# Cross-attention values weighted into a transposed output by 32-column groups

### What does this kernel compute?

```python
x = _layernorm(x + attn(x))        # 16 heads of 64, 2 null keys, l2-normed q and k, causal, ALiBi
x = _layernorm(x + xattn(x, ctx))  # 16 heads of 8, 64 context tokens
x = _layernorm(x + ffn(x))         # per core: (x @ W1.T + b1) @ W2.T + b2
...
scores = jnp.einsum('bshd,bthd->bhst', qh, kh) / jnp.sqrt(d)     # xattn
attn = jax.nn.softmax(scores, axis=-1)
ctx = jnp.einsum('bhst,bthd->bshd', attn, vh)
out = ctx.reshape(b, sq, e) @ wo.T + bo
```

### What was edited?

Cross-attention's turned probabilities become the moving operand. The values of a head pair, padded to 32 columns, are stationary; four 32-column groups write four partition ranges of one bank, and two such rounds add up, so that the weighted values come out with channels on partitions. The softmax sums come out in the same layout from equal matmuls with a tile of ones. The value bias is added to the values by a matmul. VectorE takes the reciprocal of the sums and multiplies; the turn and ScalarE's copy are gone. Four small bf16 matmuls stand between the null-key matmuls, and two ahead of them. A layernorm's Newton steps on one unit become `tensor_scalar`. The order of steps on all engines and the table of banks are new.

```diff
 def merged_nulls():
     for c in range(HP):
         mm = pe.matmul(ps('wn', 0)[:, pair], wqT_s[:, c, :], nkT[:, pair], start=True, stop=True)
+        if c % 2 == 0:
+            pe.matmul(ps('wn', 0)[:, SEQ:2 * SEQ], warm[:, 0:P], warm[:, 0:SEQ], start=True, stop=True)
...
+def sum_cross_probs(u):
+    pe.wait_ge(xones_shaped, 3)
+    pe.wait_ge(xpT_copied, 2 * (u + 1))
+    take('xden', u, xden_inverted, u + 1)
+    for e in range(2):
+        for a in range(XHALF // 2):
+            p = 2 * a + e
+            mm = pe.matmul(ps('xden', u)[XM * a:XM * (a + 1), 0:P], xones[:, XM * e:XM * (e + 1)],
+                           xpT[p // 4][:, P * (p % 4):P * (p % 4 + 1)], start=(e == 0), stop=(e == 1))
+    mm.then_inc(xden_done, 1)
...
 def weigh_cross_values(u):
-    for p in range(XHALF):
-        mm = pe.matmul(ps('xpv', u)[:, XW * p:XW * (p + 1)], xpT[p // 4][:, P * (p % 4):P * (p % 4 + 1)],
-                       vexp[b][:, p, :], start=True, stop=True)
+    for e in range(2):
+        for a in range(XHALF // 2):
+            p = 2 * a + e
+            mm = pe.matmul(ps('xpv', u)[XM * a:XM * (a + 1), 0:P],
+                           vexp[b][:, P * e + XM * a:P * e + XM * (a + 1)],
+                           xpT[p // 4][:, P * (p % 4):P * (p % 4 + 1)], start=(e == 0), stop=(e == 1))
...
-def turn_cross_out(u):
-    pe.transpose(ps('xoT', u)[:, 0:P], xo[:, u, :], ident[:]).then_inc(xoT_ready, 1)
...
 # TensorE's list, early
 project_qk(0, 5)
+project_qk(0, 6)
 project_v(0, 0)
-project_qk(0, 6)
-project_v(0, 1)
 project_qk(0, 7)
 turn_null_keys()
-project_v(0, 2)
+keep_warm(2)
 merged_nulls()
 xn_turn(1)
 project_nulls(0)
...
 # VectorE
+def newton_column(y0, v, tmp, res):
+    steps.mark(dve.tensor_scalar(tmp, y0, -0.5, y0, ALU.mult, ALU.mult))
+    steps.wait(dve)
+    steps.mark(dve.tensor_scalar(tmp, v, EPS, tmp, ALU.add, ALU.mult))
+    steps.wait(dve)
+    return dve.tensor_scalar(res, tmp, 1.5, y0, ALU.add, ALU.mult)
...
+def invert_cross_sums(u):
+    dve.wait_ge(xden_done, u + 1)
+    dve.reciprocal(xrden[:], ps('xden', u)[:, 0:P]).then_inc(xden_inverted, 1)
...
 def norm_cross_out(u):
-    steps.mark(dve.reciprocal(den2, pv[:, :, 2 * XD:XV]))
-    steps.wait(dve)
-    dve.tensor_tensor(xo[:, u, :]..., pv[:, :, 0:2 * XD]..., den2..., ALU.mult).then_inc(xo_normed, 1)
+    dve.tensor_tensor(xoT[u % 2][:], ps('xpv', u)[:, 0:P], xrden[:], ALU.mult).then_inc(xoT_normed, 1)
...
 # ScalarE
-def copy_xoT(u):
-    act.activation(xoT[u % 2][:], ps('xoT', u)[:, 0:P], ACT.Identity, bias=xb[:, 2:3]).then_inc(xoT_copied, 1)
```

More of the change, by code:

```diff
@@ L32 @@
 XHALF = XH // 2
-XV = 2 * XD + 2
-XW = 64
+XM = 32
+XSTEP = 144
 INTER = 512
@@ L53 @@
 BANK = {
[L54 to L77, removed]
+    'nkT': '7',
+    'wn': '2',
+    'nullv': '7',
+    'ctx': '23',
+    'ffn': '26',
+    'xnT': '33',
+    'qk': '5164761443764552',
+    'nullraw': '50',
+    'v': '32773434',
+    'qkT': '1470136135621475',
+    'scores': '137615452045315026346501',
+    'probsT': '364406017023374537410215',
+    'pv': '10510232',
+    'pnT': '7432',
+    'y': '6233',
+    'x1T': '4543',
+    'xs': '67401654',
+    'xqT': '7702',
+    'xsT': '02566076',
+    'xpv': '6107',
+    'xden': '4715',
+    'y2': '6204',
+    'x2T': '6426',
+    'h2': '7342',
 }
@@ L216, in program @@
         kexp = [sb(f"kexp{b}", [P, XHALF, CTX]) for b in range(NB)]
-        vexp = [sb(f"vexp{b}", [P, XHALF, XW]) for b in range(NB)]
+        vexp = [sb(f"vexp{b}", [P, 2 * XSTEP + XD]) for b in range(NB)]
+        xones = sb("xones", [P, 2 * 48 + XD])
         xmax = sb("xmax", [P, U, XH])
         xp = [sq[:, XH * CTX * k:XH * CTX * (k + 1)].rearrange("p (h k) -> p h k", k=CTX) for k in range(2)]
-        xrden = sb("xrden", [P, U, XH])
+        xrden = sb("xrden", [P, P])
         xpT = [sb(f"xpT{k}", [P, 512]) for k in range(2)]
-        xo = xn
         xoT = [sb(f"xoT{k}", [P, P]) for k in range(2)]
@@ L440, in context_kv @@
                         mm = pe.matmul(ps('ctx', 1)[CTX * half:CTX * (half + 1), P * b:P * (b + 1)],
-                                       ctxT_s[:, CTX * b:CTX * (b + 1)], xw[:, 2, :], start=True, stop=True)
+                                       ctxT_s[:, CTX * b:CTX * (b + 1)], xw[:, 2, :], start=True, stop=False)
+                        mm = pe.matmul(ps('ctx', 1)[CTX * half:CTX * (half + 1), P * b:P * (b + 1)],
+                                       xb[:, 2:3].broadcast_to([P, CTX]), ident[:], start=False, stop=True)
                 mm.then_inc(kvx_ready, 1)
@@ L658, in _ @@
             project_qk(1, 1)
+            turn_qk(0, 0)
             project_qk(1, 2)
-            turn_qk(0, 0)
+            turn_qk(0, 1)
             project_qk(1, 3)
-            turn_qk(0, 1)
             turn_qk(0, 2)
             turn_qk(0, 3)
+            scores(0, 0)
+            merge_ffn()
             project_qk(1, 4)
-            scores(0, 0)
+            project_qk(1, 5)
+            scores(0, 1)
             turn_qk(0, 4)
-            merge_ffn()
-            project_qk(1, 5)
             turn_qk(0, 5)
-            scores(0, 1)
+            project_v(0, 1)
@@ L687, in _ @@
-            turn_qk(1, 0)
-            turn_probs(0, 3)
+            project_nulls(1)
+            turn_probs(0, 0)
+            turn_qk(0, 7)
+            project_v(0, 2)
+            turn_ffn()
+            context_kv()
+            weigh_values(0, 0)
+            turn_nulls(0)
+            scores(1, 1)
+            scores(1, 2)
+            turn_qk(1, 0)
+            turn_probs(0, 1)
+            turn_probs(0, 2)
+            project_v(0, 3)
+            turn_qk(1, 1)
+            turn_probs(0, 3)
@@ L705, in _ @@
-            context_kv()
-            turn_qk(1, 4)
+            turn_qk(1, 3)
+            turn_qk(1, 4)
+            scores(1, 3)
+            join_heads(0, 0)
+            join_heads(0, 1)
+            turn_probs(1, 0)
             turn_qk(1, 5)
             turn_qk(1, 6)
-            turn_probs(1, 3)
+            turn_probs(1, 1)
             turn_qk(1, 7)
+            turn_probs(1, 2)
+            project_v(1, 1)
             scores(2, 0)
@@ L714, in _ @@
             x1_turn(0)
+            project_v(1, 2)
+            project_v(1, 3)
+            turn_probs(1, 3)
+            turn_probs(1, 4)
             weigh_values(1, 0)
             weigh_values(1, 1)
+            weigh_values(1, 2)
+            weigh_values(1, 3)
+            weigh_values(1, 4)
             turn_nulls(1)
             cross_q(0)
-            turn_probs(1, 4)
             turn_probs(1, 5)
-            weigh_values(1, 2)
-            weigh_values(1, 3)
             turn_probs(1, 6)
+            turn_probs(1, 7)
             cross_scores(0)
-            turn_probs(1, 7)
-            weigh_values(1, 4)
+            scores(2, 3)
+            join_heads(1, 0)
+            scores(3, 0)
+            turn_probs(2, 0)
             weigh_values(1, 5)
@@ L729, in _ @@
             weigh_values(1, 7)
-            scores(2, 3)
-            join_heads(1, 0)
+            turn_probs(2, 1)
+            turn_cross_probs(0, 0)
+            turn_probs(2, 2)
             join_heads(1, 1)
-            turn_cross_probs(0, 0)
-            project_v(1, 3)
-            turn_probs(2, 0)
+            scores(3, 1)
+            turn_probs(2, 3)
             turn_cross_probs(0, 1)
[L737 to L742, removed]
-            weigh_cross_values(0)
[L744 to L749, removed]
+            turn_probs(2, 4)
+            turn_probs(2, 5)
+            weigh_values(2, 0)
+            sum_cross_probs(0)
+            weigh_values(2, 1)
+            weigh_cross_values(0)
             weigh_values(2, 2)
@@ L752, in _ @@
             turn_nulls(2)
-            turn_probs(2, 5)
+            turn_probs(2, 6)
+            x1_turn(1)
             merge_cross_heads(0)
-            turn_cross_probs(1, 0)
-            turn_probs(2, 6)
             turn_probs(2, 7)
-            turn_cross_probs(1, 1)
+            cross_q(1)
             weigh_values(2, 4)
             weigh_values(2, 5)
+            cross_scores(1)
             weigh_values(2, 6)
@@ L765, in _ @@
             turn_probs(3, 0)
+            x2_turn(0)
             turn_probs(3, 1)
-            x2_turn(0)
-            weigh_cross_values(1)
+            turn_cross_probs(1, 0)
+            turn_cross_probs(1, 1)
             feed_forward(0)
             turn_probs(3, 2)
+            weigh_values(3, 0)
             x1_turn(2)
-            weigh_values(3, 0)
+            turn_probs(3, 3)
+            weigh_values(3, 1)
             turn_nulls(3)
             cross_q(2)
-            weigh_values(3, 1)
-            turn_probs(3, 3)
+            sum_cross_probs(1)
             cross_scores(2)
@@ L780, in _ @@
             join_heads(3, 0)
-            turn_cross_out(1)
             join_heads(3, 1)
+            weigh_cross_values(1)
+            keep_warm(2)
+            merge_cross_heads(1)
             turn_cross_probs(2, 0)
[L784 to L787, removed]
             x1_turn(3)
```

(248 more changed lines are left out.)

131 lines of the change are left out of this document (44 added, 87 removed).

### Where does the old version spend its time?

The page is one execution under the profiler, slowest core; times in us unless marked ns, Lnnn a source line. Parts: engine busy times, 40 slices in busy tenths (PEclk is TensorE's granted clock), DMA queues, the critical chain, the costliest instruction groups (busy, mean ns, idle before and its releaser), DMA issues.

```text
span 132.3 us, 2859 instructions; the slowest of 8 cores (127.4 to 132.3 us)
## 1 busy us (share of the span) xinstructions
PE 117.9 (89%) x872; PEld 83.6 (63%) x872; DVE 97.1 (73%) x359; ACT 91.1 (69%) x283; POOL 51.5 (39%) x62
## 2 busy tenths in 40 slices
PE   5967998799999996999999999999999999969930
PEld 2322437336885565688887688979799598447610
DVE  3420699907899999984898895799978676585772
ACT  3205869159999899788999898898874664364321
POOL 0028504705801893589039583074156100200010
PEclk9999999559999999999999999999999999999995
DMA  5699876000000000000000000000000000000000
GB/s 46 124 179 347 262 151 149 13 5 0 2 0 0 0 5 0 0 0 0 7 0 2 0 5 0 0 5 0 2 7 0 20 0 2 5 0 0 20 21 21
DMA packets 5967, 4.64 MB, mean 35 GB/s; under 512 B 1856, under 2 KB 5056, under 8 KB 5952
## 3 DMA queue, kind: packets, MB, share of 16 engines
q1 hardware_dynamic: 5520, 4.26, 13.8%
q10 hardware_dynamic: 432, 0.20, 0.6%
HBM read 4.20 MB, written 0.26 MB: 34 GB/s over the span
## 4 chain that ended last, share of the span: by engine, by line
PE 69%; DVE 15%; DMA 7%; issue 4%; ACT 3%; SPq 1%; ACTq 0%; DVEq 0%
PE ps L474 12%; PE ps L518 8%; DMA wqk<-w_kv 7%; PE ps L545 7%; PE ps L530 6%; PE ps L562 6%; PE ps L500 5%; PE ps L492 5%; PE ps L603 4%; PE ps L585 3%; PE ps L593 2%; DVE xmax L1022 2%; DVE nulld L979 2%; DVE pr_second L971 2%; PE ps L428 1%
## 5 line engine op out<-in xcount | busy, mean ns | idle before, releaser
L474 PE MATMUL ps<-wqk,xnT 128*128 128x512 f32 x32 | 18.4, 694 | 3.1 <-DVE xnT L912 2.2
L1532 POOL TENSOR_TENSOR qk<-qk,rn 128x1024 f32<-128x1024 f32 x8 | 15.1, 1902 | 13.5 <-DVE rn L839 13.4
L1541 POOL TENSOR_TENSOR pr_second<-pr_second,rden 128x512 f32<-128x512 f32 x12 | 12.3, 1039 | 15.0 <-DVE rden L990 15.0
L1267 ACT ACTIVATE qk<-ps 128x512 f32<-128x512 f32 x14 | 8.2, 588 | 10.3 <-PE ps L474 10.3
L1309 ACT ACTIVATE pr_second<-pr_second,nmin 128x256 f32<-128x256 f32 (+1 forms) x32 | 14.1, 447 | 0.3 <-DVE nmin L971 0.3
L518 PE MATMUL ps<-kT,qT 64*128 64x128 f32 (+1 forms) x128 | 13.1, 339 | 0.0
L545 PE MATMUL ps<-pT,val 128*64 128x128 f32 x192 | 12.9, 278 | 0.0
L971 DVE CUSTOM_DVE_ANT_0 pr_second<-ps,alibi,nullmin 128x256 f32<-128x256 f32 (+1 forms) x32 | 11.6, 413 | 0.8 <-PE ps L518 0.8
L474 PEld LDWEIGHTS ps<-wqk,xnT 128*128 128x128 f32 x32 | 6.2, 216 | 9.5 <-issue 6.8
L518 PEld LDWEIGHTS ps<-kT,qT 64*128 64x128 f32 x128 | 9.7, 187 | 3.6 <-issue 2.4
L545 PEld LDWEIGHTS ps<-pT,val 128*64 128x64 f32 x192 | 10.3, 137 | 2.5 <-issue 2.3
(11 more groups left out here) (141 smaller groups left out, 278.6 us busy)
## 6 DMA issues: line engine op xcount, KB each, us to landing
wqk<-w_q SPq DMA_DIRECT2D x2, 256.0 KB, 6.3
wqk<-w_kv SPq DMA_DIRECT2D x2, 256.0 KB, 9.4
wv<-w_kv SPq DMA_DIRECT2D x1, 512.0 KB, 10.4
pr_second<-wqT SPq DMA_DIRECT2D x1, 512.0 KB, 7.4
wo<-wout SPq DMA_DIRECT2D x1, 512.0 KB, 5.0
kT<-w1b SPq DMA_DIRECT2D x1, 258.0 KB, 4.0
xin<-x SPq DMA_DIRECT2D x2, 128.0 KB, 5.5
kT<-w2T SPq DMA_DIRECT2D x1, 256.0 KB, 4.3
```

The lines of the kernel that those rows point to most:

```text
L474: pe.matmul(ps('qk', QK_CHUNKS * n + c)[:], xnT[n][:, tok], wqk[:, col], start=True, stop=True).then_inc(qk_ready, 1)
L1532: pool.tensor_tensor(v, v, rn[:, NT * n + t, H * k:H * (k + 1)].unsqueeze(2).broadcast_to([P, H, DH]), ALU.mult).then_inc(qk_normed, 1)
L1541: pool.tensor_tensor(pr[u][:, hs, :], pr[u][:, hs, :], rden[:, u, hs].unsqueeze(2).broadcast_to([P, heads, P * (t + 1)]), ALU.mult).then_i ...
```

### How long did it take before?

| what | before |
|---|---|
| times, three runs | 134.8, 149.49 and 149.83 us (median 149.49) |
| profiled execution | 134.13 us; span of its slowest core, core 0, 132.3 us |
| spans of the eight cores | 127.4 us (core 1); the others 130.3 to 132.3 |
| busy, core 0, share of the span | PE 89%, DVE 73%, ACT 69%, POOL 39% |
| PE busy from 36 to 95 us, core 0 | 57.63 of 59.00 us |
| PE busy from 95 to 110 us, core 0 | 15.00 of 15.00 us |
| PE busy from 110 to 119 us, core 0 | 7.23 of 9.00 us |
| PE busy from 119 to 132.3 us, core 0 | 7.22 of 13.30 us |
| granted PE clock from 24 to 30 us | core 0 0.55, core 1 1.00, the others 0.61 to 0.81 |
| chain that ended last, by engine | PE 69%, DVE 15%, DMA 7%, issue 4%, ACT 3% |

### What happened to the run time?

The edit saved 3.9% of the run time.

The kernel after takes 129.09, 128.87 and 129.56 us, the kernel before 134.72 and 134.8 us: a ratio of 0.9614, 95% interval 0.9566 to 0.9661, about 5.2 us faster. A fourth execution after, which the ratio leaves out, took 131.17 us: one of its cores, at a mean clock of 0.961, spans 129.3 us. The median of all four is 129.32 us. The profiled execution after took 129.09 us; its cores span 124.7 to 127.2 us, the slowest is core 5.

What follows compares the result with a forecast made beforehand. TensorE was taken to bound about 36 to 110 us, then a serial three-engine chain; -3.1 - 1.8 - 1.5 + 0.6 = -5.8 us on 134.8, with 128.8 us predicted, range 125 to 142.

Steps and rivals of the forecast that it cites:

- TensorE bounds the middle, a serial chain the end: TensorE, busy nearly throughout, bounds about 36 to 110 us; afterwards a serial chain through three engines sets the end.
- four 32-column groups overlap twice as well as two halves: Cross-attention matmuls: four groups halve 0.064 us a record, so a unit takes about 1.0 us instead of 1.97.
- 3.1 us on the TensorE-bound path: Three units, each saving 0.95 us in matmuls plus about 0.1 of the turn's throughput, give about 3.1 us.
- the reciprocal moves beside the values: Tail: the reciprocal runs beside the values' matmuls; counted within the tail's gain of about 1.8 us.
- The tail gains 1.8 us: Last unit's turn and copy (0.34, 0.38 us) go, reciprocal moves, matmuls shorten: about 1.8 us saved.
- counted as nothing: Layernorm's Newton steps: their change was given no effect on the time.
- The wait of 1.59 us stays: Early stretch: TensorE's 1.59 us wait remains, so only half of the possible full-clock saving is counted.
- the fillers are worth half of 2.9 us: Early projections: fillers may hold TensorE's clock; full clock would save 2.9 us, of which 1.5 is counted.
- the moved projections cost 0.6: Early stretch: two value projections moved behind the wait cost up to 1.7 us, counted as 0.6.
- The sum, 5.8 us: Whole kernel: -3.1 - 1.8 - 1.5 + 0.6 = -5.8 us, on the undisturbed 134.8 us.
- The upper part of the range: Whole kernel: upper part of 125 to 142 us, for a median falling on runs with a disturbed die.

Runs made afterwards that it cites:

- the cross-attention alone: Kernel before with only the cross-attention part, old order of all else, old Newton steps, no new fillers, sums in banks 5, 4, 6, 0; ratio 1.0003.
- the early stretch alone: Kernel before with kscale moved ahead of the queries' norms and six bf16 fillers around the null-key matmuls; ratio 0.9694; 131.3, 130.36 and 131.12 us.

### Why was the prediction right or wrong?

The main cause of the gain lies at 20 to 30 us, and the cross-attention's new form gains nothing by itself. In the kernel before, a product of one column (kscale) on VectorE was caught behind GpSimd's normalization and took 1.86 us instead of 0.15; TensorE waited 1.5 us for what stood behind it, and then ran three projections in 5.46 us that take 2.84 at full clock. Moving that product and adding six bf16 fillers between and ahead of the null-key matmuls, in the kernel before and with nothing else of the change, gave a ratio of 0.9694 (0.956 to 0.9827), some 4.1 of the 134.35 us that the kernel before took on that chip. The whole change gave 0.9614 (0.9566 to 0.9661). By these times what the other parts add, 0.8%, lies within the intervals.

Core by core they add more. The median span over all executions is 131.3 us before and 128.0 with the early stretch alone, on one chip, and 125.3 with the whole change, beside 131.1 in the profiled execution before: 3.3 of some 5.8 us. Cores that kept full clock from 21 to 30 us end the last join of self-attention's heads at 104.05 us before (one core), at 104.3 to 105.8 with the early stretch alone (six), at 104.67 with the cross-attention alone (one), and at 101.6 to 102.8 with the whole change (six). So some 2 us come from neither part by itself. On such cores TensorE was busy 57.64 of 59 us from 36 to 95 us before, 56.75 with the cross-attention alone and 58.37 after: the new order of steps, which leaves fewer gaps, is the likely source, but no run changed it alone.

- *TensorE bounds the middle, a serial chain the end; four 32-column groups overlap twice as well as two halves.* The overlap was right: sums and values together took 1.09 us a unit, near the 1.0 that was forecast. That TensorE bounds the middle was concluded from its being busy, and did not hold in the old order, as the next step shows.
- *This gives 3.1 us on the TensorE-bound path.* Here the forecast failed. The cross-attention part alone, in the old order, had a ratio of 1.0003 (0.9954 to 1.0052). The freed time of TensorE became idle time, and VectorE's reciprocals grew from 0.255 to 0.948 us. The forecast took time off the busiest engine and priced nothing that the same step adds on VectorE; "the reciprocal moves beside the values" left out that it grew from 16 columns to 128. The size was off too: the 1.97 us of old matmuls is the third unit's figure, and the first two units, inside the busy stretch, took 1.73 and 1.74, so that about 0.65 could be saved in each and not 0.95. With the new order some of this may have counted; that is open.
- *The tail gains 1.8 us.* Failed: from the end of the last join of heads to the end of the span it took 23.3 us before and 23.1 after. The turn and the copy did go, but little was waiting for them. With the cross-attention alone, in the old order and with the old Newton steps, the tail took 127.7 - 104.67 = 23.0 us, against 127.4 - 104.05 = 23.35 before, on one core each at the same clock. Before, VectorE had spent the turn and the copy on another unit's layernorm and waited only 0.38 us at their end, which was all that their going could save there, while the reciprocal ahead of that work grew by 0.7 us. In the whole change two more things show on the chain: units 2 and 3 arrive together, so that their last turns and Newton iterations run one behind the other, and a Newton step takes 0.213 us instead of 0.158. The chain of the tail after has 15 such steps, 15 * 0.055 = 0.8 us, which were counted as nothing. No run takes these two apart.
- *The wait of 1.59 us stays, the fillers are worth half of 2.9 us, and the moved projections cost 0.6: 0.9 us in all.* Mis-sized, and for a wrong reason. Delaying kscale in the kernel after by two 0.1 us copies brought back the wait (a kscale of 1.79 us) and took 132.1 us against 129.1; the median core took about 4 us longer. The wait was not for the data's arrival: it hung on which of two engines started first, by 0.04 to 0.07 us. By the traces the projections that were counted as a cost are what turned that round, since moving them ended the null-key matmuls earlier. The fillers were worth more than half: without them five of six cores fell to half clock even where nothing was caught, and the median core took about 2.9 us longer.
- *The sum, 5.8 us.* Its terms give 129.0 us; the 128.8 that was forecast is 0.2 less without a reason. It came near the 5.2 measured by luck: 4.9 us were counted for a cross-attention that brought nothing by itself, and 0.9 for an early stretch that brought 3.3 to 4.1. The upper part of the range, kept for a median as long as the 149.49 us before, was not needed.

The row that held the answer had been in sight: the chain before names kscale (0.11 us at 21.88) just ahead of the 1.59 us of "issue", and a product of 128 x 1 elements that takes 1.86 us in VectorE's timeline, and 0.15 on core 1, does not compute for that long.

### What carries over to other kernels?

Look for instructions that take many times longer than their size explains, and see what the other engines started just before; a wait can hide inside an instruction's own time, where no list of waits shows it. Put a VectorE operation with two SBUF inputs well ahead of a long GpSimd operation, or behind what the next engine needs; the kernel after has it right by 0.07 us only. Before taking a gain for time freed on the busiest engine, price what the same rewrite adds on the engines around it, in the new shapes, and look what they do during the steps that go: a step that another engine's work hides saves only the wait at its end.

### What did the runs show of the hardware?

- Matmuls of four columns left TensorE at half clock although it was busy throughout: in the kernel before with kscale moved ahead and no fillers, TensorE of one core was busy 2.99 of 3.00 us from 21 to 24 us and 3.00 of 3.00 from 24 to 27, and the granted clock was 0.71 and then 0.50. It was not the same on all cores of one program: with the six fillers added, core 0 kept 1.00 and core 2 fell to 0.82 from 24 to 30 us, on the same list of instructions.
- A `tensor_scalar` on one column with a column as its second scalar took 0.213 us, a `scalar_tensor_tensor` for the same step 0.158.
- The reciprocal took 0.255 us for 16 columns and 0.948 for 128, (0.948 - 0.255) / 112 = 0.006 us a column.
